# Row sums of the odd heads in a batch's first half: from ScalarE's accumulator to a VectorE reduction, in a 16-head cross-attention

## The chip, the cores and the metric

The kernel runs on one core of a Trainium2 chip. The metric is the device time in microseconds of one execution, as the median of several. TensorE (PE) multiplies matrices and transposes, ScalarE (ACT) takes exponents and copies, VectorE (DVE) reduces, scales and copies, GpSimd (POOL) does small side work and indirect transfers, and SyncE (SP) issues the plain transfers. Each engine runs its own list of instructions in order, and semaphores hold an instruction until another engine has got far enough.

## The reference

Four blocks follow each other on x of 16 batches of 128 rows by 128 features: an attention with one head, a sparse feed-forward network, the attention with 16 heads, and a second sparse feed-forward network. The change is in the third block. Cut to it:

```python
def _L1_xattn_ref(hidden_states, encoder_hidden_states, Wq, Wk, Wv, Wo, bo):   # 16 heads of 64
    q, k, v = hidden_states @ Wq, encoder_hidden_states @ Wk, encoder_hidden_states @ Wv
    ...                                            # each split into 16 heads
    scores = jnp.einsum('bhsd,bhkd->bhsk', q, k) * scale      # 128 x 128 per batch and head
    probs = jax.nn.softmax(scores, axis=-1)
    out = jnp.einsum('bhsk,bhkd->bhsd', probs, v)
    ...
    return out @ Wo + bo
x = x + _L1_xattn_ref(_layernorm(x, axis=-1), ctx_768, ...)
```

The softmax of a row is exp(score - row's maximum) divided by the sum of these exponents over the row's 128 keys.

## The kernel before, in words

All data stays in on-chip memory, and the order of the work on each engine is written out by hand. The 16-head attention is a loop over the 16 batches b, unrolled. Each batch has two halves, u = 0 and u = 1, of eight heads. The eight heads of a half are four pairs, and the even heads (a = 0) and the odd heads (a = 1) have a tile each: four heads of 128 by 128, so 128 partitions by 512 values. Tile k = 2u + a has the buffers `prob[k]` (named pb in the profile), `nmax[k]` (the negated row maxima) and `psums[k]` (the row sums, 128 by 4).

For one half the work goes as follows. PE's `scores(b, s, u)` writes the scores of both tiles into PSUM banks 2 and 3 (16 matmul instructions); it waits until ACT has finished both tiles of exponents of the half before, since they lie in the same two banks. DVE's `peak(b, u)` reduces both banks to maxima (L1839, two instructions). ACT's `exp(b, u)` makes the exponents head by head (L1425, four instructions a tile). DVE's `sums(b, u)` adds up the even tile (L1851), and for the odd tile ACT's instruction has `accum_out`, which puts each head's row sums straight into `psums`; in the trace each such exponent is followed by an instruction of its own that reads the accumulator. DVE's `normalise(b, u)` takes the reciprocal of the sums (L1861) and multiplies the tile with it (L1862), first the even and then the odd tile. In the second half the layer norm's end and an eviction (`between`, L1871) stand between the two.

PE's `transposes_p(b, u)` then transposes the even tile and the odd tile (L932, four instructions each), each once DVE has normalised it. ACT copies the transposed tiles out of PSUM (`copy_pT`, L1417; DVE takes the odd tile of u = 1, L1846). `attend` multiplies with the values, `project_out` with the output weights. `fill(b, i)`, i = 0 to 3, are four pieces of the projections for a later pair of batches, and their results are evicted by ACT (i = 0 to 2) and by DVE (i = 3, `evict`, L1871).

The order on PE within a batch, with what matters of the waits:

```python
scores(b, s, 0)                         # waits for exp(b-1, 1)
transposes_p(b - 1, 1); fill(b, 0); fill(b, 1); attend(b - 1, 1 - s, 1)
scores(b, s, 1)                         # waits for exp(b, 0), both tiles
transposes_p(b, 0)                      # even tile, then odd tile: C_prob00, C_prob01
project_out(b - 1); fill(b, 2); attend(b, s, 0); fill(b, 3)
project_v(b + 1)                        # its second part waits for DVE's evict of fill(b, 3)
```

DVE's order is `body(b)`: `split_x`, `peak(b, 0)`, `copy_pT(b - 1)`, `sums(b, 0)`, `normalise(b, 0)`, `peak(b, 1)`, the layer norm's moments and the addition of the output projection, `sums(b, 1)`, `normalise(b, 1)` with `evict(b)` in it, `copy_v(b + 1)`. `link` makes DVE wait for the end of the instruction that it is given before it takes the next. Most matmuls stand under L665, the line of a helper.

Of the kernel before, what the change touches and what calls it, by code (L numbers as in the profile page):

```python
# [19 lines left out]
ALU = mybir.AluOpType  # L20
ACT = mybir.ActivationFunctionType
AX = mybir.AxisListType
# [28 lines left out]
def stretch(ap, axis, n):  # L51

    return ap.broadcast_to([n if k == axis else m for k, m in enumerate(ap.shape)])


def build(nc, x, ctxT, Wq0, bq0, Wk0, bk0, Wv0, bv0, Wg, W1, W2, Wq1, Wk1, Wv1, Wo1, bo1,
          gwi, gbi, gwo, gbo, ewi, ebi, ewo, ebo, out):
    with ExitStack() as stack:
        def sb(name, shape, dt=F32):
            return stack.enter_context(nc.sbuf_tensor(name, shape, dt))  # L60
# [3 lines left out]
        def sem(name):  # L64
            if name not in sems:
                sems[name] = stack.enter_context(nc.semaphore(name))
            return sems[name]

        def wait(eng, name, n):

            if not isinstance(n, int) or n > 0:
                eng.wait_ge(sem(name), n)
# [93 lines left out]
        prob, probT = [pb[:, i, :, :] for i in range(4)], [pb[:, 4 + i, :, :] for i in range(4)]  # L166
# [8 lines left out]
        psums = [sb(f"psums{i}", [P, GT]) for i in range(4)]  # L175
# [140 lines left out]
        class Chain:  # L316
# [5 lines left out]
            def link(self, instruction, carried=False):  # L322

                self.n += 1
                instruction.then_inc(self.sem, 1)
                self.eng.wait_ge(self.sem, self.base + self.n)
                if carried and not isinstance(self.base, int):
                    carry_wait(self.eng)
# [11 lines left out]
        def carry_wait(eng):  # L340


            if eng is nc.vector:
                eng.tensor_copy(carrier[:], neghalf[:, 0:1])
            else:
                eng.tensor_tensor(carrier_p[:], neghalf[:, 0:1], neghalf[:, 0:1], ALU.add)
# [907 lines left out]
        def _(act):  # L1254
# [164 lines left out]
            def exp(b, u):  # L1419

                for a in range(2):
                    act.wait_ge(sem(f"C_max{u}{a}"), b + 1)
                    wait(act, f"C_ptr{u}{a}", b)
                    for h in range(GT):
                        last = act.activation(prob[2 * u + a][:, h, :], ps[2 + a][:, h, :], ACT.Exp,  # L1425
                                              bias=nmax[2 * u + a][:, h:h + 1],
                                              accum_out=psums[2 * u + a][:, h:h + 1] if a == 1 else None)
                    last.then_inc(sem(f"C_exp{u}{a}"), 1)

            def copy_x(b):  # L1430
# [42 lines left out]
            for b in range(B):  # L1473
                copy_x(b)
                if b > 0:
                    copy_pT(b - 1, 1)
                exp(b, 0)
                if b > 0:
                    copy_heads(b - 1, 1)
                evict(b, 0)  # L1480
                evict(b, 1)
                copy_pT(b, 0)
                exp(b, 1)
                evict(b, 2)
                copy_heads(b, 0)
                if 1 <= b < B - 1:
                    copy_v(b + 1, 1 - b % 2)
# [55 lines left out]
        def _(dve):  # L1543
            chain = Chain(dve, "dve")
            link = chain.link
# [307 lines left out]
            def normalise(b, u, between=None):  # L1853

                for a in range(2):
                    if a == 1:
                        if between:
                            between()
                        dve.wait_ge(sem(f"C_exp{u}1"), b + 1)
                    k = 2 * u + a  # L1860
                    link(dve.reciprocal(psums[k][:], psums[k][:]))  # L1861
                    dve.tensor_tensor(prob[k][:], prob[k][:], stretch(psums[k][:].unsqueeze(2), 2, P), ALU.mult)\  # L1862
                        .then_inc(sem(f"C_prob{u}{a}"), 1)
# [23 lines left out]
            def body(b):  # L1887
                split_x(b)
                peak(b, 0)
                if b > 0:  # L1890
                    copy_pT(b - 1)
                sums(b, 0)
                normalise(b, 0)
                peak(b, 1)
                tiles = norm_tiles(b)
                if DENSE * GT <= b + 3 < B:
                    combine(b + 3)
                moments(tiles, 2 * G + b + 3)
                if b > 0:
                    add_out(b - 1)  # L1900
                sums(b, 1)

                def between():

                    norm_end(b, tiles)
                    if b < B - 2:
                        evict(b)

                normalise(b, 1, between)
                if 1 <= b < B - 1:  # L1910
                    copy_v(b + 1, 1 - b % 2)
# [171 lines left out]
```

## Time and profile before

| | us |
|---|---|
| median of 3 runs (414.21 to 414.25) | 414.21 |
| the profiled execution's own time | 416.24 |
| its span, first to last instruction | 414.5 |
| PE busy in the span | 371.4 (90%) |
| DVE busy | 305.0 (74%) |
| ACT busy | 252.1 (61%) |
| POOL busy | 159.3 (38%) |

The shares are means over the whole span, over four blocks with different limits. The attention with 16 heads takes the stretch from about 134 to 344 us. One batch of it takes 13.46 us in the steady part, and what a change in it costs or saves is multiplied by up to 16.

### The profile page before, as it was taken

What the parts mean: (1) busy time and instruction counts of PE and PEld (TensorE: products, weight loads), DVE (VectorE), ACT (ScalarE), POOL (GpSimd) and SP (SyncE); (2) the same over time, 40 slices, a digit from 0 to 9 for tenths busy, and PEclk for the clock granted to TensorE, in tenths of its full rate; (3) what the DMA queues carried; (4) which work ended last, traced back from release to release, by engine and by line L of the source; (5) the groups of instructions that cost most, each with busy time, mean ns of one, the idle gap of its engine ahead of it and who ended that gap; (6) DMA issues with size and microseconds to landing.
All of it is one profiled execution on the core that took longest, in us unless ns stands there. A gap on an engine that the chain in (4) does not pass through costs nothing.

```text
span 414.5 us, 9760 instructions
## 1 busy us (share of the span) xinstructions
PE 371.4 (90%) x3299; PEld 312.4 (75%) x3299; DVE 305.0 (74%) x891; ACT 252.1 (61%) x764; POOL 159.3 (38%) x252
## 2 busy tenths in 40 slices
PE   2969897989899799999999999999999898997897
PEld 1656776958798688888888888888888675677586
DVE  3368945746852788888888888898887876779573
ACT  1655573244466786768776876778676775860413
POOL 3274475672811423543265334642333126211200
PEclk9968998899999999999999999999999999999999
DMA  5940210133342000000000073000000000000003
GB/s 173 305 165 2 71 47 32 40 114 99 102 111 73 21 8 25 13 14 13 14 22 16 7 287 152 16 12 4 1 2 2 0 2 2 2 0 2 0 4 101
DMA packets 20831, 21.48 MB, mean 52 GB/s; under 512 B 2952, under 2 KB 18416, under 8 KB 20272
## 3 DMA queue, kind: packets, MB, share of 16 engines
q1 hardware_dynamic: 19248, 17.73, 13.8%
q0 software_dynamic: 1536, 3.15, 2.6%
q8 instruction: 27, 0.44, 0.4%
q14 instruction: 20, 0.16, 0.1%
HBM read 15.17 MB, written 5.70 MB: 50 GB/s over the span
## 4 chain that ended last, share of the span: by engine, by line
PE 65%; ACT 13%; DVE 12%; issue 7%; DMA 2%; SPq 1%; POOL 1%; DVEq 0%; ACTq 0%
PE ps L665 54%; ACT pb L1425 9%; PE ps L932 6%; DVE qk L1871 1%; DVE qk L1955 1%; SPq L356 1%; ACT xng L1308 1%; DMA bv0r<-in_bv 1%; PE ps L726 1%; DVE xs L1623 1%; DVE xs L1751 1%; DMA xload<-xd 1%; PE ps L780 1%; ACT pb L1277 1%; DVE xng L1568 1%
## 5 line engine op out<-in xcount | busy, mean ns | idle before, releaser
L1425 ACT ACTIVATE pb<-ps,nmax 128x128 f32<-128x128 f32 x256 | 78.5, 395 | 1.8 <-DVE nmax L1839 1.8
L497 POOL TENSOR_TENSOR rstd<-var,neghalf 128x4 f32<-128x4 f32 x25 | 25.9, 1037 | 133.4 <-DVE var L1562 133.4
L1839 DVE TENSOR_REDUCE nmax<-ps 128x4 f32<-128x512 f32 x64 | 41.3, 686 | 10.1 <-PE ps L665 10.1
L1862 DVE TENSOR_TENSOR pb<-pb,psums 128x512 f32<-128x512 f32 x64 | 44.7, 698 | 2.2
L1417 ACT COPY pb<-ps 128x512 f32<-128x512 f32 x48 | 26.6, 589 | 29.4 <-PE ps L932 29.4
L665 PE MATMUL ps<-w,hid 128*128 128x128 f32 (+1 forms) x252 | 36.7, 287 | 0.6 <-issue 0.5
L665 PE MATMUL ps<-pb,v 128*64 128x128 f32 x512 | 35.0, 279 | 1.5 <-DVE pb L1846 1.4
L932 PE MATMUL ps<-ident,pb 128*128 128x128 f32 x256 | 35.2, 280 | 0.5 <-DVE pb L1862 0.5
L529 POOL DMA_INDIRECT shifted<-yd,topiD x24 | 27.0, 1124 | 20.1 <-DMA yd<-hid 14.3
L665 PEld LDWEIGHTS ps<-w,hid 128*128 128x128 f32 x252 | 33.1, 201 | 1.6 <-issue 1.2
L665 PEld LDWEIGHTS ps<-pb,v 128*64 128x64 f32 x512 | 27.4, 136 | 7.2 <-issue 3.5
L1425 ACT ACTIVATION_READ_ACCUMULATOR pb<-ps,nmax 128x1 f32 x128 | 32.1, 251 | 0.0
L665 PE MATMUL ps<-wo,headsT 128*128 128x128 f32 x256 | 31.3, 275 | 0.7 <-issue 0.7
L932 PEld LDWEIGHTS ps<-ident,pb 128*128 128x128 f32 x256 | 27.4, 141 | 5.3 <-DVE pb L1862 1.5
L665 PEld LDWEIGHTS ps<-wo,headsT 128*128 128x128 f32 x256 | 29.8, 192 | 0.9 <-issue 0.9
L1851 DVE TENSOR_REDUCE psums<-pb 128x4 f32<-128x512 f32 x32 | 21.9, 686 | 7.1 <-ACT pb L1425 6.6
L518 POOL DMA_INDIRECT xd<-xng,topiD x24 | 23.4, 975 | 8.8 <-issue 6.7
L1518 ACT COPY pb<-ps 128x1024 bf16<-128x1024 bf16 x8 | 7.6, 1023 | 28.0 <-PE ps L1172 28.0
L665 PE MATMUL ps<-qk 64*128 64x128 f32 x256 | 18.6, 284 | 4.6 <-ACT pb L1425 4.1
L1557 DVE BATCH_NORM_STATS2 stats<-xs 128x6 f32<-128x128 f32 x64 | 15.2, 283 | 9.3 <-DMA ctx_all<-in_ctxT 5.0
L665 PEld LDWEIGHTS ps<-qk 64*128 64x128 f32 x256 | 15.8, 187 | 7.7 <-issue 6.7
L665 PE MATMUL ps<-xTc,w1c 128*128 128x128 f32 x124 | 19.4, 279 | 2.3 <-DVE xTc L1728 2.3
(297 smaller groups left out, 951.4 us busy)
## 6 DMA issues: line engine op xcount, KB each, us to landing
w<-in_W SPq DMA_DIRECT2D x2, 1024.0 KB, 9.0
ewis<-in_ewi SPq DMA_DIRECT2D x1, 2048.0 KB
ewos<-in_ewo SPq DMA_DIRECT2D x1, 2048.0 KB
xload<-xd SPq DMA_DIRECT2D x31, 64.0 KB, 2.0
yd<-hid SPq DMA_DIRECT2D x15, 128.0 KB, 1.8
xs<-in_x SPq DMA_DIRECT2D x4, 256.0 KB, 6.2
out_x<-xs SPq DMA_DIRECT2D x4, 256.0 KB, 2.9
ctx_all<-in_ctxT SPq DMA_DIRECT2D x4, 192.0 KB, 7.8
```

Source lines behind the costliest of these rows:

```text
L497: pool.tensor_tensor(rstd[:], var[:], neghalf[:], ALU.pow).then_inc(sem("ln_rstd"), 1)
L518: pool.indirect_dma_start(xrows, bass.IndirectOffsetOnAxis(ap=slots[:, GT * g + t, k:k + 1], axis=0), xnB(g)[:, t, :], None).then_inc(sem( ...
L529: pool.indirect_dma_start(gathered[b % 2][:, k, :], None, yd.rearrange("c p d -> (c p) d"), bass.IndirectOffsetOnAxis(ap=yslots[:, b, k:k ...
L665: return pe.matmul(dst, lhsT, rhs, start=start, stop=stop)
L932: last = pe.transpose(ps[4 + a][:, h, :], prob[2 * u + a][:, h, :], ident[:])
L1417: act.copy(probT[2 * u + a][:], ps[4 + a][:]).then_inc(sem(f"C_pT{u}{a}"), 1)
L1425: last = act.activation(prob[2 * u + a][:, h, :], ps[2 + a][:, h, :], ACT.Exp, bias=nmax[2 * u + a][:, h:h + 1], accum_out=psums[2 * u + a ...
L1518: act.copy(pickT[:, GT * q:GT * (q + 1), :, :], bank).then_inc(sem("E_pickT"), 1)
L1557: last = dve.bn_stats(stats[:, t, :], src)
L1839: dve.tensor_reduce(nmax[2 * u + a][:], ps[2 + a][:], AX.X, ALU.max, negate=True)\
L1851: link(dve.tensor_reduce(psums[2 * u][:], prob[2 * u][:], AX.X, ALU.add))
L1862: dve.tensor_tensor(prob[k][:], prob[k][:], stretch(psums[k][:].unsqueeze(2), 2, P), ALU.mult)\
```

## The change

ACT's exponents write row sums only for the odd tile of the second half (u = a = 1). For the odd tile of the first half DVE adds up the finished exponents itself, with a reduction of 128 by 512 between its wait for `C_exp01` and the reciprocal. No semaphore, buffer or order of other work changes.

```diff
                     for h in range(GT):
                         last = act.activation(prob[2 * u + a][:, h, :], ps[2 + a][:, h, :], ACT.Exp,
                                               bias=nmax[2 * u + a][:, h:h + 1],
-                                              accum_out=psums[2 * u + a][:, h:h + 1] if a == 1 else None)
+                                              accum_out=psums[2 * u + a][:, h:h + 1] if u == a == 1 else None)
                     last.then_inc(sem(f"C_exp{u}{a}"), 1)
...
             def normalise(b, u, between=None):
 
                 for a in range(2):
+                    k = 2 * u + a
                     if a == 1:
                         if between:
                             between()
                         dve.wait_ge(sem(f"C_exp{u}1"), b + 1)
-                    k = 2 * u + a
+                        if u == 0:
+                            link(dve.tensor_reduce(psums[k][:], prob[k][:], AX.X, ALU.add))
                     link(dve.reciprocal(psums[k][:], psums[k][:]))
```

On DVE, in the first half of a batch in the steady part (psums are the row sums, pb the exponents, nmax the maxima of the second half's scores), there stands before:

```order
L1851 TENSOR_REDUCE psums<-pb 128x4
L1861 RECIPROCAL psums<-psums 128x4
L1862 TENSOR_TENSOR pb<-pb,psums 128x512
L1861 RECIPROCAL psums<-psums 128x4
L1862 TENSOR_TENSOR pb<-pb,psums 128x512
L1839 TENSOR_REDUCE nmax<-ps 128x4 x2
```

and now, with the later lines two higher:

```order
L1851 TENSOR_REDUCE psums<-pb 128x4
L1863 RECIPROCAL psums<-psums 128x4
L1864 TENSOR_TENSOR pb<-pb,psums 128x512
L1862 TENSOR_REDUCE psums<-pb 128x4
L1863 RECIPROCAL psums<-psums 128x4
L1864 TENSOR_TENSOR pb<-pb,psums 128x512
L1839 TENSOR_REDUCE nmax<-ps 128x4 x2
```

One reduction has come in between the even tile's multiplication and the odd tile's reciprocal, and all that DVE does from there on stands one instruction later.

On ACT, in the first half of batch 1 (an operand "pb,psums" is an exponent with its accumulator):

```order
 L1440 CAST xTh<-ps 128x128
 L1417 COPY pb<-ps 128x512
-L1425 ACTIVATE pb<-ps,nmax 128x128 x4
-L1425 ACTIVATE pb,psums<-ps,nmax 128x128 x4
+L1425 ACTIVATE pb<-ps,nmax 128x128 x8
 L1470 COPY headsT<-ps 128x512
 L1458 ACTIVATE qT<-ps 128x512 x2
```

The four accumulating exponents are gone from the first half, and the exponents there are eight alike; the rows around them stay as they are. On PE no instruction changes.

## Rows read from the trace of the kernel before

**Rows 1.** The page's first part: busy time, share of the span and instructions.

```profile
span 414.5 us, 9760 instructions
PE 371.4 (90%) x3299; PEld 312.4 (75%) x3299; DVE 305.0 (74%) x891; ACT 252.1 (61%) x764; POOL 159.3 (38%) x252
```

**Rows 2.** Busy time by stretch, the 16-head attention; length first, then engines, clock, DMA.

```profile
134.00:344.00 210.00, 198.91 (x1955) 171.13 (x1956) 179.28 (x418) 156.43 (x548) 81.39 (x134) 1.00 0.09 31
```

**Rows 3.** The chain that ended last, one batch of it: start, length, what.

```profile
255.04 2.04 ACT pb L1425 x10
...
257.21 1.16 PE ps L665 x16
258.37 1.02 PE ps L932 x8
259.40 4.44 PE ps L665 x44
...
263.86 0.70 DVE qT L1871
```

**Rows 4.** Timeline of ACT, the same batch's first half: start, length, instruction.

```profile
254.53 1.40 ACT L1425 ACTIVATE pb<-ps,nmax 128x128 f32<-128x128 f32 x5
...
255.88 0.40 ACT L1425 ACTIVATE pb<-ps,nmax 128x128 f32<-128x128 f32 x1
...
256.81 0.25 ACT L1425 ACTIVATION_READ_ACCUMULATOR pb<-ps,nmax 128x1 f32 x1
```

**Rows 5.** Timeline of DVE, the same batch; idle time before, and its releaser, in brackets.

```profile
255.71 0.69 DVE L1851 TENSOR_REDUCE psums<-pb 128x4 f32<-128x512 f32 x1 [0.35 <-ACT pb L1425]
256.43 0.18 DVE L1861 RECIPROCAL psums<-psums 128x4 f32<-128x4 f32 x1
256.64 0.69 DVE L1862 TENSOR_TENSOR pb<-pb,psums 128x512 f32<-128x512 f32 x1
257.25 0.17 DVE L1861 RECIPROCAL psums<-psums 128x4 f32<-128x4 f32 x1
257.45 0.69 DVE L1862 TENSOR_TENSOR pb<-pb,psums 128x512 f32<-128x512 f32 x1
258.41 1.29 DVE L1839 TENSOR_REDUCE nmax<-ps 128x4 f32<-128x512 f32 x2 [0.27 <-PE ps L665]
...
263.13 0.34 DVE L1568 TENSOR_SCALAR xnD<-xs,mv,rstd 128x128 f32<-128x128 f32 x1
263.39 0.34 DVE L1568 TENSOR_SCALAR xn<-xs,mv,rstd 128x128 f32<-128x128 f32 x1
263.86 0.69 DVE L1871 TENSOR_SCALAR qT<-ps 128x512 f32<-128x512 f32 x1
```

**Rows 6.** Timeline of PE: the second half's scores of two batches, and what follows.

```profile
243.75 1.16 PE L665 MATMUL ps<-qk 64*128 64x128 f32 x16 [0.31 <-ACT pb L1425]
...
257.21 1.16 PE L665 MATMUL ps<-qk 64*128 64x128 f32 x16 [0.32 <-ACT pb L1425]
258.30 1.09 PE L932 MATMUL ps<-ident,pb 128*128 128x128 f32 x8
259.23 1.95 PE L665 MATMUL ps<-wo,headsT 128*128 128x128 f32 x16
```

**Rows 7.** Timeline of DVE at the last batch: the last tile's multiplication.

```profile
342.59 0.78 DVE L1862 TENSOR_TENSOR pb<-pb,psums 128x512 f32<-128x512 f32 x1
```

**Rows 8.** Timeline of PE there: four transposes that waited for it, and the next matmul.

```profile
343.42 0.66 PE L932 MATMUL ps<-ident,pb 128*128 128x128 f32 x4 [0.51 <-DVE pb L1862]
343.92 0.59 PE L665 MATMUL ps<-xT_all,gwis 128*128 128x512 f32 x1
```

**Rows 9.** All instructions on the row sums: count, ns shortest/median/longest, first and last start.

```profile
L1862 DVE TENSOR_TENSOR pb<-pb,psums x64: 691/692/880, 137.9 to 342.6; 128x512 f32<-128x512 f32 x64
L1851 DVE TENSOR_REDUCE psums<-pb x32: 685/686/687, 137.0 to 340.6; 128x4 f32<-128x512 f32 x32
```

**Rows 10.** Who waited for the exponents of L1425, in us and times.

```profile
PE ps L665: 7.0, 16
```

## The prediction, made before the run

> **What bounds the kernel now.** I read the busy times first, then the chain of waits, and then the timelines of ACT, DVE and PE over one batch. The page's first part gives PE 90% of the span, DVE 74%, ACT 61% [rows 1]. In the 16-head attention alone PE is busy 198.91 of 210.00 us (95%), DVE 179.28 (85%), ACT 156.43 (74%) [rows 2]. So no engine there has room to spare without bound, and which of them decides must be read from the chain. From the scores of one batch's second half to the next batch's is 257.21 - 243.75 = 13.46 us [rows 6]. The chain through such a batch has two parts. In the first half it runs over ACT: its exponents (2.04 us of them) let PE begin the second half's scores at 257.21. From there it stays on PE: scores, eight transposes at 258.37, then 4.44 us of matmuls with no gap, until DVE's eviction at 263.86, which lets PE go on to the next batch [rows 3]. The reader is to see two things. PE waited 0.32 us ahead of these scores, for ACT, and over the whole stage 16 such waits make 7.0 us [rows 6, 10]: there the change would help. And DVE isn't in this part of the chain at all, but it is close behind it.
>
> **How close DVE is.** In that half DVE starts the even tile's sum at 255.71, its reciprocal at 256.43, its multiplication at 256.64, the odd tile's reciprocal at 257.25 and its multiplication at 257.45, done at 257.45 + 0.69 = 258.14 [rows 5]. PE wants the odd tile for the fifth of eight transposes. They start at 258.30 and the matmul after them at 259.23 [rows 6], 0.93 us for eight, so the fifth starts at 258.30 + 4 x 0.117 = 258.77. The odd tile is ready 0.63 us ahead of that.
>
> **What the change removes.** The first tile's four exponents and the first of the second tile take 1.40 us, the last of them about 0.40, so one starts every (1.40 - 0.40) / 4 = 0.25 us and the fifth at 254.53 + 1.00 = 255.53. The sixth, behind an accumulator read, starts at 255.88: 0.35 us apart. The last read ends at 256.81 + 0.25 = 257.06 [rows 4]. Without accumulation the last exponent would start at 255.53 + 3 x 0.25 = 256.28 and end 0.40 later, at 256.68. That is 0.38 us sooner. PE's scores can start 0.15 after that, as they do now (257.06 to 257.21 [rows 4, 6]), at about 256.83, and the even tile's transposes too. Taken alone this would shorten each batch by 0.3 to 0.4 us.
>
> **What it adds.** One reduction of 128 x 512 values in SBUF with a `link` behind it. The same form stands 32 times in the trace at 685 to 687 ns [rows 9], and from its start to that of the reciprocal behind it, which waits for it, are 256.43 - 255.71 = 0.72 us [rows 5]. It starts where the reciprocal stood, at 257.25, since the odd exponents are done by 256.68. Then:
> reciprocal 257.25 + 0.72 = 257.97; multiplication + 0.21 (256.43 to 256.64) = 258.18; done + 0.69 = 258.87 [rows 5].
> What PE makes of a late tile is seen once, at the last batch: the multiplication ends at 342.59 + 0.78 = 343.37, the four transposes start at 343.42 (0.05 later), and the matmul after them at 343.92 (0.50 later) [rows 7, 8]. So the odd tile's transposes start at 258.87 + 0.05 = 258.92, and the output projection at 259.42, where it was 259.23 [rows 6]: **0.19 us later**. The 0.38 us won ahead of it are turned into a gap of PE between the fourth and the fifth transpose. From there PE's block runs without a gap as before, so the piece that DVE evicts is done 0.19 us later, at 263.86 + 0.19 = 264.05 [rows 3].
>
> **The page on waits.** The row has 0.72 us from the reduction to its waiting reciprocal, against 0.61 from a multiplication of like length (256.64) to the reciprocal that doesn't wait for it (257.25) [rows 5]; the wait costs 0.11 us. The Trainium skill (VectorE: DVE Perf Modes, The DRAIN you can't avoid) holds that each VectorE instruction drains before the next begins and that a semaphore in between costs nothing more. By that the added step would be 0.61 us and the shift 0.08; the trace disagrees with it by those 0.11 us, and my sum goes by the row.
>
> **What follows on DVE.** All of it moves: the two maxima of the second half, the layer norm's moments, the addition of the projection, the second half's sum and multiplication, and the eviction. The maxima started at 258.41 after 0.27 us of idle time. Now DVE comes free for them 0.61 us after the odd multiplication's start (as 256.64 to 257.25), at 258.79: 0.38 us later, since 0.34 of the 0.72 go into slack there [rows 5]. From there on it works without gaps up to the layer norm's last instruction at 263.39, which lets the next start 0.26 us later (as 263.13 to 263.39), at 263.65; the eviction began at 263.86 for PE's sake, so there are 0.21 us of slack [rows 5]. With 0.38 more DVE is ready at 264.03. PE delivers at 264.05. The two are level, and the eviction, PE's next matmuls and the next batch all come 0.19 us later. DVE's cover is thus used up to 0.02 us: whatever the reduction costs beyond my 0.72 delays a batch through PE's transposes and through the eviction alike, and isn't hidden by either. ACT has to copy the transposed odd tile 0.19 us later, and its exponents of the second half follow by as much; DVE wants them 0.38 later than before, so no wait arises there. The exponents with accumulators of the second half are untouched.
>
> **The sum.** All 16 batches have the pattern (16 waits of PE for the exponents [rows 10]); those without this eviction have the same transposes. 16 x 0.19 = 3.0 us. On the profiled execution that is a span of 414.5 + 3.0 = 417.5 us, and about 419.3 of its own time; on the median of the runs, 2.03 us below the profiled time, 414.21 + 3.0 = **417.2 us**, 0.7% slower. From below: were the four late transposes paced as the eight (0.47 instead of 0.50), the shift is 0.16, or 2.6 us. From above: multiplications reach 880 ns at times instead of 692 [rows 9]; were one in three of the odd ones so, 0.06 us more each, 4.0 us in all. So 416.8 to 418.2 for this case by itself.
>
> **The rivals.**
> 1. *Faster*: the start of the second half's scores decides, and the batch follows it. PE waited there 16 times for ACT, and the chain runs through these exponents, which speaks for it. It would save up to 16 x 0.38 = 6.1 us, 408.1. Its condition is that the odd tile be ready by the time that the moved transposes want it, 258.77 - 0.38 = 258.39, and no gain at all is left once it ends later than 258.77 - 0.05 = 258.72, which means an added step over 0.72 - 0.15 = 0.57 us. The reduction by itself takes 0.686 [rows 9]. Chance 0.05.
> 2. *No change*: PE's delay is swallowed somewhere in the batch. For it speaks only that PE is idle for 0.32 us of each; that gap lies ahead of the late transposes, and the 4.44 us behind them have none [rows 3, 6]. 414.2 us. Chance 0.08.
> 3. *DVE decides*: the eviction waits for DVE with its whole shift of 0.38 us, because the slack at 263.65 isn't usable: 16 x 0.38 = 6.1 us, 420.3. With no slack anywhere it would be 16 x 0.72 = 11.5 us, 425.7, but DVE idles before the maxima (0.27) and before the even sum (0.35) [rows 5]. Chance 0.08. The Trainium skill (Perfetto Trace Analysis, Identifying Performance Opportunities) would have one look to the most occupied engine first; here DVE is the fuller of the two that trade work (85% against 74%), and the trace agrees that work moves to the wrong one, but not that DVE's fill is what sets the price.
> 4. *The wait is free*: the added step costs 0.61 us, the shift is 0.08, 16 x 0.08 = 1.3 us, 415.5. The rows of the same pair of instructions speak against it (0.72 [rows 5]). Chance 0.03. This is the case of the page on VectorE named above.
>
> **How the numbers follow.** Forecast 0.76, the rivals 0.05, 0.08, 0.08 and 0.03. A measurement of this kernel can tell about 0.2%, 0.8 us, from no change. Slower by more holds the forecast and rivals 3 and 4: 0.87. Within 0.2%: 0.08. Faster: 0.05. The range for 8 in 10 takes in the forecast's own, rival 4, and the near part of rival 3, where DVE is a little later than PE: 415.5 to 419.0.
>
> **What the profile after would show.** The waits of PE for L1425 ahead of the second half's scores gone or below 0.1 us; scores about 0.4 us sooner after the even exponents' start; the transposes split into four and four, with a wait of PE for DVE's multiplication of some 0.5 us between them, 16 times; 16 more reductions of 0.686 us; 64 fewer accumulator reads; the period 13.65 us instead of 13.46; and the eviction within 0.05 us of PE's end. The prediction is wrong if the period doesn't grow, if the eviction starts after an unbroken run of DVE well behind PE's matmuls (rival 3), or if the reduction runs at another length beside POOL's and ACT's accesses.

## The result and the profile after

The changed kernel took 419.44 us (median of 4 runs, 418.08 to 421.09), the kernel before beside it 414.23 (4 runs, 414.21 to 414.64): ratio 1.0114, 95% interval 1.0087 to 1.0141, slower. (The ratio is the recorded one; the two medians divided give 1.0126, inside its interval.) A second comparison, later, gave 417.28 (12 runs) against 415.42 (23 runs): 1.0047, 1.0027 to 1.0067. Slower as forecast both times. The forecast of 3.0 us lies between the two differences, 5.2 and 1.9 us; that it does is partly chance, since both hold time from outside the attention, and the attention's own 2.8 us below is what tests it.

First the page of the kernel after, with the busy times that answer to [rows 1], and the row of its 16-head attention that answers to [rows 2].

```profile
span 419.3 us, 9712 instructions
PE 374.1 (89%) x3299; PEld 311.7 (74%) x3299; DVE 312.7 (75%) x907; ACT 250.5 (60%) x700; POOL 158.9 (38%) x252
```

```profile
134.60:347.50 212.90, 201.94 (x1955) 170.92 (x1956) 188.02 (x434) 154.62 (x485) 81.24 (x134) 1.00 0.09 31
```

The span grew by 4.8 us. DVE has 16 more instructions, ACT 64 fewer. The stretch of the attention is 2.9 us longer, at the full 2.4 GHz in both kernels. From the first scores (133.87 before, 134.56 after) to the start of the last row of multiplications with the values (344.95 and 348.46) it is 211.08 and 213.90 us: 2.82 us more. This figure, here called **the stretch**, is what the experiments below are read by, since the rest of a run varies by more than the differences in question.

The waits have changed hands. The first row is PE's waits for the exponents of L1425, in us and times, to set beside [rows 10]; the second is the page's row of the transposes, with PE's idle time ahead of them at its end (0.5 us before):

```profile
PE ps L665: 1.9, 3
```

```profile
L932 PE MATMUL ps<-ident,pb 128*128 128x128 f32 x256 | 38.7, 283 | 5.6 <-DVE pb L1864 5.6
```

The three waits that are left stand ahead of the second half's scores of batches 0, 14 and 15.

The timeline of DVE in the same batch as [rows 5]:

```profile
258.92 0.69 DVE L1864 TENSOR_TENSOR pb<-pb,psums 128x512 f32<-128x512 f32 x1
259.53 0.68 DVE L1862 TENSOR_REDUCE psums<-pb 128x4 f32<-128x512 f32 x1
260.25 0.18 DVE L1863 RECIPROCAL psums<-psums 128x4 f32<-128x4 f32 x1
260.46 0.69 DVE L1864 TENSOR_TENSOR pb<-pb,psums 128x512 f32<-128x512 f32 x1
261.07 1.28 DVE L1839 TENSOR_REDUCE nmax<-ps 128x4 f32<-128x512 f32 x2
...
266.03 0.34 DVE L1568 TENSOR_SCALAR xn<-xs,mv,rstd 128x128 f32<-128x128 f32 x1
266.29 0.69 DVE L1873 TENSOR_SCALAR qT<-ps 128x512 f32<-128x512 f32 x1
```

The reduction stands between the even tile's multiplication and the odd tile's reciprocal; 0.72 us from its start to the reciprocal's. The maxima follow without the idle time of before, and the eviction starts 0.26 us after the start of the layer norm's last instruction, as closely as these rows show one instruction behind another of that length, where before it stood 0.47 behind it. In the other batches of the steady part it is 0.26 to 0.30 us.

The timeline of ACT there (with [rows 4]), then that of PE (with [rows 6]):

```profile
256.81 2.18 ACT L1425 ACTIVATE pb<-ps,nmax 128x128 f32<-128x128 f32 x8
```

```profile
245.48 0.71 PE L665 MATMUL ps<-qk 64*128 64x128 f32 x8
...
259.13 1.16 PE L665 MATMUL ps<-qk 64*128 64x128 f32 x16
260.23 0.66 PE L932 MATMUL ps<-ident,pb 128*128 128x128 f32 x4
261.20 0.66 PE L932 MATMUL ps<-ident,pb 128*128 128x128 f32 x4 [0.32 <-DVE pb L1864]
261.70 1.95 PE L665 MATMUL ps<-wo,headsT 128*128 128x128 f32 x16
```

Counted from the start of the even tile's exponents (254.53 before, 256.81 after), the scores of the second half moved from 2.68 to 2.32 us, 0.36 sooner; the output projection from 4.70 to 4.89, 0.19 later. The eight transposes have split into four and four, with PE waiting for DVE's multiplication in between: 260.46 + 0.69 = 261.15, and PE starts at 261.20. From one batch's second-half scores to the next's (245.48 to 259.13) are 13.65 us instead of 13.46; the twelve periods between batch 1's and batch 13's scores are 13.55 to 13.66 us where they were 13.37 to 13.47.

### The profile page after: what moved, and what is told of

The parts are those of the page before. It is cut to its first block, busy times and chain, and to the rows that moved or that the text cites. A ratio compares the mean times of both kernels' runs of the same rounds, so it can differ in the third digit from the quotient of the medians.

```text
span 419.3 us, 9712 instructions
## 1 busy us (share of the span) xinstructions
PE 374.1 (89%) x3299; PEld 311.7 (74%) x3299; DVE 312.7 (75%) x907; ACT 250.5 (60%) x700; POOL 158.9 (38%) x252
## 4 chain that ended last, share of the span: by engine, by line
PE 43%; DVE 36%; issue 9%; ACT 7%; DMA 4%; SPq 2%; POOL 1%; DVEq 0%; ACTq 0%
PE ps L665 36%; DVE pb L1864 6%; DVE psums L1851 5%; ACT pb L1425 4%; DVE nmax L1839 3%; PE ps L932 3%; DMA ctx_all<-in_ctxT 3%; DVE stats L1557 2%; DVE psums L1862 2%; DVE psums L1863 2%; DVE xs L1735 2%; SPq L356 1%; DVE mv L1560 1%; DVE xnD L1568 1%; DVE xs L1623 1%
## 5 line engine op out<-in xcount | busy, mean ns | idle before, releaser
L1425 ACT ACTIVATE pb<-ps,nmax 128x128 f32<-128x128 f32 x256 | 74.2, 391 | 1.8 <-DVE nmax L1839 1.8
L1417 ACT COPY pb<-ps 128x512 f32<-128x512 f32 x48 | 28.2, 588 | 30.9 <-PE ps L932 29.3
L932 PE MATMUL ps<-ident,pb 128*128 128x128 f32 x256 | 38.7, 283 | 5.6 <-DVE pb L1864 5.6
L1470 ACT COPY headsT<-ps 128x512 f32<-128x512 f32 x32 | 18.9, 592 | 4.5 <-PE ps L665 4.3
L1395 ACT ACTIVATE hid<-ps 128x256 f32<-128x256 f32 x31 | 11.9, 384 | 14.1 <-PE ps L665 14.1
```

The source lines that it names most:

```text
L932: last = pe.transpose(ps[4 + a][:, h, :], prob[2 * u + a][:, h, :], ident[:])
L1417: act.copy(probT[2 * u + a][:], ps[4 + a][:]).then_inc(sem(f"C_pT{u}{a}"), 1)
L1470: act.copy(headsT[:, GT * u:GT * (u + 1), :], ps[6 + u][:]).then_inc(sem(f"C_hT{u}"), 1)
```

## The experiments

| kernel | the stretch, us | against before | a batch | all of it, ratio to before (95%) |
|---|---|---|---|---|
| before | 211.08 | | 13.46 | |
| changed | 213.90 | +2.82 | 13.64 | 1.0114 (1.0087 to 1.0141) |
| changed, again | 213.90 | +2.82 | 13.65 | 1.0047 (1.0027 to 1.0067) |
| ACT's half alone | 205.23 | -5.85 | 13.10 | not comparable |
| DVE's half alone | 213.88 | +2.80 | 13.65 | 1.0071 (1.0054 to 1.0088) |
| changed in batches 0 to 7 | 212.43 | +1.35 | 13.65, 13.46 | 1.0031 (1.0010 to 1.0052) |
| DVE reduces 3 heads | 211.83 | +0.75 | 13.52 | 1.0020 (0.9992 to 1.0048) |
| DVE reduces 2 heads | 210.05 | -1.03 | 13.38 | 0.9927 (0.9907 to 0.9947) |
| DVE reduces 2 heads, again | 209.65 | -1.43 | 13.38 | 0.9952 (0.9929 to 0.9975) |
| DVE reduces 1 head | 209.85 | -1.23 | 13.38 | 0.9959 (0.9924 to 0.9993) |
| before, with a small copy on DVE | 211.28 | +0.20 | 13.47 | 0.9997 (0.9969 to 1.0025) |
| changed, with the same copy | 215.74 | +4.66 | 13.81 | 1.0096 (1.0060 to 1.0132) |

### ACT's half alone

```diff
-                        if u == 0:
-                            link(dve.tensor_reduce(psums[k][:], prob[k][:], AX.X, ALU.add))
-                    link(dve.reciprocal(psums[k][:], psums[k][:]))
+                    link(dve.reciprocal(psums[k][:], psums[0 if k == 1 else k][:]))
```

> ACT's half of the change alone: no accumulation for the odd tile of the first half, and no reduction on DVE either; the odd tile's factor is taken from the even tile's, so its values are not the softmax's. Tile theory (the added reduction makes the odd tile come late for PE's transposes; the loss of each batch is the latency of that tile alone): PE's second-half scores start about 0.38 us sooner and nothing takes it back, so the period falls from 13.46 to about 13.1 to 13.15 us, 16 x 0.3 = 5 to 6 us less, 408.5 to 409.5 us. Rival (PE's start isn't what a batch hangs on, the loss comes from elsewhere): within 1 us of 414.2.

The stretch took 205.23 us, 5.85 less, at 13.10 us a batch: the tile theory's number. PE's timeline in the same batch shows how: the scores aren't waited for and the eight transposes run in one piece:

```profile
251.43 1.16 PE L665 MATMUL ps<-qk 64*128 64x128 f32 x16
252.52 1.09 PE L932 MATMUL ps<-ident,pb 128*128 128x128 f32 x8
253.45 1.95 PE L665 MATMUL ps<-wo,headsT 128*128 128x128 f32 x16
```

The even exponents start at 249.11, so the scores come after 2.32 us, as in the changed kernel, and the projection after 4.34, 0.36 sooner than before and 0.55 sooner than in the changed kernel. The whole kernel took 457.43 us, so the total of the expectation was missed: it ran 3907 matmuls in place of 3299, which I put down to the altered values sending rows to other experts in the last block. Only the stretch can be compared.

### DVE's half alone

```diff
-                                              accum_out=psums[2 * u + a][:, h:h + 1] if u == a == 1 else None)
+                                              accum_out=psums[2 * u + a][:, h:h + 1] if a == 1 else None)
```

> DVE's half alone: the reduction is added, and ACT still accumulates as before, so the sum is made twice. Tile theory: the second-half scores start at their old place, but the odd tile is ready at the same time as in the changed kernel, so the stage takes the same 2.8 us more than before, and the kernel lies where the changed one does, 417.0 to 419.5 us; what ACT saves is worth nothing beside the reduction. Rival (the two effects add: 0.38 us a batch come back when ACT accumulates again): 16 x 0.3 = about 5 us slower than the changed kernel, 422 to 424 us.

PE's timeline in the same batch:

```profile
258.72 1.16 PE L665 MATMUL ps<-qk 64*128 64x128 f32 x16 [0.32 <-ACT pb L1425]
259.81 1.27 PE L932 MATMUL ps<-ident,pb 128*128 128x128 f32 x8
260.92 1.28 PE L665 MATMUL ps<-wo,headsT 128*128 128x128 f32 x10
```

The even exponents start at 256.04 there, so the scores come after 2.68 us as before, and the projection after 4.88, as in the changed kernel (4.89). The stretch is 213.88 against 213.90. So ACT's 16 x 0.36 us, worth 5.85 us alone, are worth 0.02 us beside the full reduction. The two effects don't add; the later of two arrivals counts.

### The change in half of the batches

```diff
-if u == a == 1 else None)
+if a == 1 and (u == 1 or b >= 8) else None)
...
-                        if u == 0:
+                        if u == 0 and b < 8:
```

> The change in batches 0 to 7 only; 8 to 15 as before. Tile theory: 8 x 0.18 = 1.4 us more in the 16-head attention than before, periods of 13.64 us up to batch 7 and 13.46 after; any difference beyond it (415.6) is from stretches at the lower granted clock outside this attention, and shows there in the rows. Rival (something of the whole program, such as where its instructions lie, costs the rest): about half of the full 5.2 us or all of its part outside, spread over stretches at the same clock.

The periods are 13.52 to 13.66 us up to batch 7 and 13.46 from batch 8 on (between the two, 14.01, since batch 7's scores still start early and batch 8's no longer do), and the stretch is 1.35 us longer, 8 x 0.17. The price is one per batch. By the ratio the whole kernel is 1.3 us slower (0.4 to 2.2), as the stretch has it, and not the rival's half of 5.2.

### Fewer heads for DVE: two, one, three

For two heads:

```diff
-accum_out=psums[2 * u + a][:, h:h + 1] if u == a == 1 else None)
+accum_out=psums[2 * u + a][:, h:h + 1] if a == 1 and (u == 1 or h < 2) else None)
...
-                            link(dve.tensor_reduce(psums[k][:], prob[k][:], AX.X, ALU.add))
+                            link(dve.tensor_reduce(psums[k][:, 2:4], prob[k][:, 2:4, :], AX.X, ALU.add))
```

> The odd tile of the first half is shared: ACT accumulates its heads 0 and 1, DVE reduces heads 2 and 3 (256 columns in place of 512). Tile theory: DVE's added step is 0.72 - 0.27 = 0.45 us, under the 0.57 at which the odd tile comes late; ACT's exponents end at 256.28 + 0.20 + 0.40 = 256.88 in the batch of the prediction, PE's scores start 0.18 us sooner than before, and the odd tile is ready about when its transposes are due. The period falls by about 0.1 us: 412.3 to 413.3 us, faster than both. Rival (DVE decides, any added work on it costs): 16 x about 0.1 us more than before, 415 to 416 us.

> ACT accumulates heads 0 to 2 of the odd tile, DVE reduces head 3 alone (128 columns). Tile theory: DVE's added step is about 0.32 us, ACT's exponents end 0.10 us later than with two heads each. PE's eight transposes run without a gap from 0.27 us before their old time less 0.2, so the period is between 13.28 and 13.40 us, level with or a little better than the kernel with two heads each (13.38), about 209.5 to 210.3 us in the stretch. Rival (any column taken off ACT gains): worse than two heads each, by 0.1 us a batch, 13.48.

> ACT accumulates head 0 of the odd tile, DVE reduces heads 1 to 3 (384 columns). Tile theory: 0.13 us more on DVE than with two heads each, all of it on the odd tile's way and on the eviction's, so the period is 13.38 + 0.13 = 13.51 us, about 212.0 us in the stretch, just over the kernel before. Rival (a threshold, not a slope: either all four heads cost or none): like the changed kernel, 13.64, or like the one with two heads, 13.38.

With four, three, two, one and no heads on DVE a batch takes 13.64, 13.52, 13.38, 13.38 and 13.46 us. From two heads up each head costs 0.13 us, the length of 128 more columns; with one head there is nothing more to win there, and ACT's reads cost. In every one of these kernels the batch follows PE's output projection: counted from the even exponents' start it begins after 4.89, 4.76, 4.62, 4.62 and 4.70 us. DVE and PE with two heads, same batch:

```profile
256.29 0.41 DVE L1862 TENSOR_REDUCE psums<-pb 128x2 f32<-128x256 f32 x1
256.74 0.18 DVE L1863 RECIPROCAL psums<-psums 128x4 f32<-128x4 f32 x1
256.95 0.69 DVE L1864 TENSOR_TENSOR pb<-pb,psums 128x512 f32<-128x512 f32 x1
...
262.52 0.34 DVE L1568 TENSOR_SCALAR xn<-xs,mv,rstd 128x128 f32<-128x128 f32 x1
262.78 0.69 DVE L1873 TENSOR_SCALAR qT<-ps 128x512 f32<-128x512 f32 x1
```

```profile
256.07 1.16 PE L665 MATMUL ps<-qk 64*128 64x128 f32 x16
257.16 1.19 PE L932 MATMUL ps<-ident,pb 128*128 128x128 f32 x8
258.19 0.39 PE L665 MATMUL ps<-wo,headsT 128*128 128x128 f32 x2
```

The step on DVE is 256.74 - 256.29 = 0.45 us. The even exponents start at 253.57, the scores after 2.50 us (0.18 sooner than before), the projection after 4.62 (0.08 sooner). PE's eight transposes take 0.10 us more than without a gap (1.19 in place of 1.09). The eviction begins 0.26 us after the instruction ahead of it, so DVE has no slack there either, but it doesn't set the price: from the projection to the eviction are 4.59 us (258.19 to 262.78), as in the changed kernel (261.70 to 266.29) and no more than before (4.63), and the batch gained what the projection gained. With one head PE waits 0.24 us for ACT ahead of the scores again, and the transposes have no gap:

```profile
254.56 1.16 PE L665 MATMUL ps<-qk 64*128 64x128 f32 x16 [0.24 <-ACT pb L1425]
255.65 1.10 PE L932 MATMUL ps<-ident,pb 128*128 128x128 f32 x8
```

The kernel with two heads is faster than the kernel before and than the changed one, and level with the one-head kernel (210.05 and 209.65 us against 209.85); its first comparison has it 2.5 us under the kernel before (413.21 against 415.75). It was run again:

> The kernel with two heads each, unaltered, on the same chip. By its trace the attention takes 1.03 us less than before; the first comparison had it 2.5 us faster. If the rest was clock, it lies 0.5 to 1.5 us below the kernel before here and 3.5 to 4.5 us below the changed one. Rival: 2.5 us below the kernel before again.

413.00 against 415.42, ratio 0.9952. That is 2.4 us again where the stretch gave 1.0 and 1.4, so the rival named there has the number; the interval of this second ratio, 1.0 to 2.9 us, holds the 1.4 as well, so what the other microsecond is stays open. The 0.4 us between its two stretches stands in one place: in the first trace PE's granted clock was 0.51 from 139.20 to 142.70 (1.2 GHz), at the attention's start, and the first period is 11.43 us; in the second trace the clock was 1.00 throughout, and the first period is 10.97. It lies 4.3 us under the changed kernel of the same chip (417.28), as expected.

### How much slack DVE has

```diff
                 peak(b, 1)
+                link(dve.tensor_copy(smax[:], neghalf[:]))
```

> The kernel before with one small chained copy of 128 x 4 on DVE behind the second half's maxima in each batch, about 0.2 us of DVE time. Tile theory with the prediction's 0.21 us of slack ahead of the eviction: hidden, the 16-head attention takes what it took before (211.1 us from its first scores to the end of its last transposes) to 0.5 us more. Rival (DVE's time counts in full from the start): 14 to 16 x 0.2 = about 3 us more in that stretch.

> The same small copy in the changed kernel. If the change has used up DVE's slack ahead of the eviction, as the prediction has it, the 0.2 us come through in each batch that has the eviction: 14 x 0.2 = 2.8 us more than the changed kernel's 213.9 us in that stretch, period about 13.84 us. Rival (PE's late transposes alone set the period and DVE has slack left): no more than 0.5 us over the changed kernel.

The copy with its wait takes 0.2 us of DVE. DVE's timeline around the eviction, in the kernel before with the copy, and then in the changed kernel with it:

```profile
259.78 0.16 DVE L1895 COPY smax<-neghalf 128x4 f32<-128x4 f32 x1
259.97 0.35 DVE L1735 SCALAR_TENSOR_TENSOR xs<-shifted,w,xs 128x128 f32<-128x128 f32 x1
...
263.75 0.34 DVE L1568 TENSOR_SCALAR xn<-xs,mv,rstd 128x128 f32<-128x128 f32 x1
264.02 0.69 DVE L1871 TENSOR_SCALAR qT<-ps 128x512 f32<-128x512 f32 x1
```

```profile
265.35 0.34 DVE L1568 TENSOR_SCALAR xn<-xs,mv,rstd 128x128 f32<-128x128 f32 x1
265.60 0.68 DVE L1873 TENSOR_SCALAR qT<-ps 128x512 f32<-128x512 f32 x1
```

In the kernel before, the copy vanishes into the 0.21 us ahead of the eviction: the stretch grows by 0.20 us over 16 batches, 13.47 a batch. In the changed kernel it comes through with 0.17 us in each of the eleven full periods, 1.84 us in all; I had expected 0.2 us in 14 batches, 2.8. The direction is the tile theory's and not its rival's, but in three batches with the eviction (0, 1 and 13) the copy doesn't come through, and 0.03 us a batch remained in the others. This is the only one of the twelve traces in whose steady part DVE sets the eviction: from the projection (260.80) to it (265.60) are 4.80 us where the others have 4.59 to 4.63.

### The changed kernel again

> The changed kernel unaltered, beside the kernel before on one chip. The first comparison has it 5.2 us slower, of which the trace puts 2.8 us into the 16-head attention. If the other 2.4 us are stretches at the lower clock that come and go with the execution in either kernel, the medians here lie 2.5 to 3.5 us apart, the stretch of the attention again takes 213.9 us, and the time outside it spreads over some 3 us. Rival (the change has a lasting cost outside the attention): 5 us apart again.

The stretch took 213.90 us again, to the hundredth. The medians lie 1.9 us apart (ratio 1.0047), under the 2.5 that I expected at least, and far from the 5.2 of the rival. The twelve traces differ outside the stretch too. Ahead of it the code is the same in all, yet the first scores start at 131.64 to 135.45 us. Behind it, eleven of the twelve (all but ACT's half alone) do the same work, and from the stretch's end to PE's last matmul they take 67.91 to 67.94 us, but for two: the first trace of the changed kernel with 69.25 and the kernel before with the small copy with 69.24. In both, and in no other, a stretch near 400 us ran at the lower clock. The windows of 6 us there, the columns as in [rows 2], of the kernel before, the changed one, and the one before with the copy:

```profile
396.00:402.00 6.00, 5.81 (x120) 5.00 (x119) 3.93 (x11) 0.60 (x1) 0.00 (x0) 1.00 0.00 0
```

```profile
400.00:406.00 6.00, 6.00 (x103) 5.04 (x102) 2.83 (x11) 0.37 (x1) 0.00 (x0) 0.72 0.00 0
```

```profile
396.00:402.00 6.00, 6.00 (x92) 4.82 (x93) 2.30 (x8) 0.71 (x2) 0.00 (x0) 0.72 0.00 0
```

A granted clock of 0.72 over 6 us is 3.4 us at 1.2 GHz, and it cost 1.3 us. In the 16 us ahead of the first two windows PE was busy for 12.31 us in either kernel, so its work before doesn't tell the two apart. The other 0.7 us of the changed kernel's 4.8 came ahead of the stretch (134.56 against 133.87), and there its second trace is 0.6 us below the kernel before (133.30). The time at the lower clock alone doesn't account for this: PE ran at 1.2 GHz for 17.1 us ahead of the stretch in the kernel before (24.2 to 34.5 and 68.6 to 75.4), for 13.7 in the changed kernel, which starts later, and for 10.2 in its second trace.

## Why the prediction was right, and where it missed

**What bounds the kernel, and how close DVE is: right.** ACT's half alone gained 5.85 us, so the wait for the exponents was on the path; the full reduction took all of it back, so DVE's tile was the next to come.

**What the change removes: right in kind, 0.36 us for the 0.38.** The scores moved from 2.68 to 2.32 us after the even exponents' start.

**What it adds: right.** 0.72 us for the step, 0.05 to PE's start, 0.50 to the projection, 0.19 us later in the batch that I had worked out; the trace has these four numbers as they stood in the sum. The mean over the batches is 0.18 (2.82 / 16), so the attention gave 2.8 us for 3.0. The wait of PE, forecast at some 0.5 us 16 times, is recorded at 0.32; from the fourth transpose's start to the fifth's are 0.59 us where they were 0.11. Nothing of the upper bound showed: of 64 multiplications the longest took 782 ns and the median stayed 692.

**The wait behind an instruction: by the row.** 260.25 - 259.53 = 0.72 us again from the reduction to its waiting reciprocal, against 0.61 behind a multiplication (258.92 to 259.53). It isn't that a reduction takes longer to follow: the second of the two maxima, reductions too (of PSUM), doesn't wait for the first, and starts 1.29 - 0.69 = 0.60 us after it [rows 5]. The Trainium skill (VectorE: DVE Perf Modes, The DRAIN you can't avoid) has the semaphore cost nothing; the measurement decides against it here, and a sum by it would have said 1.3 us for 2.8.

**What follows on DVE: right.** I had DVE and PE level at the eviction. In the batch shown, PE's last matmul for it ends at 265.98 + 0.28 = 266.26, DVE comes free at 266.03 + 0.26 = 266.29, and the eviction starts at 266.29. The small copy shows it from both sides: hidden before, through after.

**The sum: too small for the first comparison.** The step that missed is the last one, from the span to the median of the runs: I let all that lies outside the attention stay as it was in one profiled execution. 2.8 of the 5.2 us are in the attention. Of the rest the first trace shows 1.3 us as a stretch at the lower clock near 400 us and 0.7 us ahead of the attention; neither came again in the second trace, and the second comparison was 1.9 us. The median of 419.44 itself is above my range of 415.5 to 419.0; by the ratio it is 414.21 x 1.0114 = 418.9. The bound of 0.8 us for what a measurement can tell was read off three tight runs (414.21 to 414.25): the same kernel before gave 413.83 to 419.51 us on the chips that followed.

**The rivals.** *Faster* failed on its condition, as said: its gain is real (5.85 us), and its threshold of 0.57 us for the added step is borne out, 0.72 losing 0.18 us a batch, 0.45 gaining 0.08. With three heads the step is between them and the batch lost 0.06. *No change* and *DVE decides* didn't come; the latter's mechanism is there as a second bound just behind the first, and became the first only with the small copy in the changed kernel. *The wait is free* was wrong by the 0.11 us above.

What stays open: why the attention begins between 131.64 and 135.45 us behind the same code, and whether PE runs at the lower clock near 400 us. No experiment varied that. So it is not shown whether the change has any part in the 2.4 us outside; that the second comparison and trace lack them speaks against it.

## What to carry to other kernels

When a wait is removed, look for what arrives next and by how much: here 0.36 us sooner on one engine was worth nothing because a tile on another engine became 0.73 us later and had 0.63 us to spare. Work that can be divided needn't be moved whole: the same sum shared two heads to two gained 1.0 to 1.4 us in the stretch where moving all four lost 2.8. For such sizes compare the stretch of one trace, which repeated to 0.00 and to 0.40 us in the two kernels traced twice, beside the medians: the same change came out at 5.2 and at 1.9 us by them.

## What the runs showed of the hardware

An accumulator read is recorded with 0.25 us, but makes the next exponent of 128 x 128 start only 0.34 to 0.35 us after the one before instead of 0.25: 0.1 us each, and some 0.1 more at the end of a row of them (0.36 for four). The same reduction of 128 x 512 took 685 to 687 ns behind a wait and 677 to 680 behind an instruction that it didn't wait for. A stretch of 3.4 us at 1.2 GHz in the last block cost 1.3 us, and one at the attention's start some 0.4.
